# Masked attention kernel: row maxima transposed by one matmul, projections copied whole before they are rounded, another order and other banks at the end

## The chip, the cores and the metric

The kernel runs on one core of a Trainium2 chip. The time is the device time of one execution in microseconds (us); before the change the median of three runs is 873.33 us (873.18 to 873.39).

## What is computed

For each of 8 batches (1024 tokens, 256 channels, 4 heads of 64) the reference does one layer of attention over a graph, adds the input and normalises each token:

```python
q = split_heads(x @ Wq); k = split_heads(x @ Wk); v = split_heads(x @ Wv)
sim = jnp.einsum('bhid,bhjd->bhij', q, k) * scale
sim = jnp.where(adjacency_mask[:, None, :, :], sim, -jnp.finfo(sim.dtype).max)
attn = jax.nn.softmax(sim, axis=-1)
out = jnp.einsum('bhij,bhjd->bhid', attn, v)
out = out.transpose(0, 2, 1, 3).reshape(x.shape[0], x.shape[1], INNER)
x = _layernorm(x + (out @ Wo + bo), axis=-1)
```

All arrays are fp32; the mask is one byte per pair of tokens.

## The kernel before, in words

The work is 16 steps `s`: a batch `b` and a pair of heads `pp`. Each step has 8 blocks `n`; a block is one half of the queries (`f = n // 4`, 512 of them) against two tiles of 128 keys (`a` = 0, 1). For each block and `a`, "scores" (`scores`, L385 and L391) makes two banks of PSUM, one for each head: three matmuls on rounded parts (fp32r) and one that subtracts the row's maximum. VectorE (DVE) adds the mask in place (`mask`, L598), ScalarE (ACT) takes the exponential into `probs` (`exp`, L760) and sets the bank free, GpSimd (POOL) adds up `probs` (L948, L951), and "att" (`attend_tile`, L403) multiplies `probs` with the values into `ot_ps`, two further banks, one for each half of the queries. The step's row maxima are found a step ahead: "max" (`maxima`) makes products of the upper parts alone (L420), and DVE adds the other mask and reduces (L607). After blocks 3 and 7 the maxima of 512 queries stand as columns in `m`. "mt" (`rows`, L427) transposes them by two fp32 matmuls with the identity, one for each half of the array's columns, into one bank; DVE spreads the result into `mrow` (L622), which the scores of the next half step read.

"prj" projects queries or keys for the step after next (`project`, L452) into one bank. ACT then reads that bank twice: `high_part` (L790) writes the rounded upper part into `staged` (`hi`), `whole_part` (L798) the unrounded values into `plain`; the second sets the bank free (`prj_out`). POOL subtracts the two into the lower part (`low_part`, L936, which reads and writes `staged`). "v" (L464) makes values, "o" the output projection (`output`, L490), to which DVE adds the residual (L640); "l" (L482) sums `psums` over the keys, from which ACT (L812, L782, L784, L779) and POOL (L911 `ratio`, L916 `exact`) make the reciprocal in `rsum`. `normalise` (DVE, L634) multiplies a finished half of `ot_ps` with it and writes `ot`.

Two things set the order. The function `phase_order` writes out by hand, for each block, which steps follow one another; each engine runs through the same list and takes from it what is its own. And six banks of PSUM (`all_banks`) are dealt out in turn: `BankRing.take` gives a step the next one or two banks, and TensorE (PE) waits until the bank's last holder has let go of it (`bank_free`: ACT's exponential for scores, ACT's `prj_out` for a projection, DVE's reduction for maxima). A step that is absent skips its turn.

The transposition before the change:

```python
for half in COLUMNS:
    last = nc.tensor.matmul(bank[half, 0:P], m[:, half], ident[:], start=True, stop=True)
```

The end is written out apart (from L559). The last half step's row sums are not left to POOL alone: PE multiplies the `probs` of blocks 5, 6 and 7 with a column of ones (L572, L578), in two banks of 256 queries each, takes the first output projection between them, and ends with the other three (L490). The two sum banks come from the ring:

```python
first, = take("o", 0, B, 0)
banks = [take("l", 1, B, 0)[0], take("l", 1, B, 0)[0]]
```

Of the kernel before, what the change touches and what calls it, by code (L numbers as in the profile page):

```python
# [26 lines left out]
def phase_order(pp, first=False, last=False):  # L27

    extra = {
        0: {0: [("v", 3), ("split", 0)], 1: [("o", 0)], 2: [("prj", (0, 2))], 3: [("prj", (1, 2))], 4: [("o", 1), ("split", 1)], 5: [("o", 2)],
            6: [("prj", (2, 2)), ("conv", 0)], 7: [("prj", (3, 2))]},
        1: {0: [("prj", (0, 2)), ("dev", 0)], 1: [("o", 3)], 2: [("prj", (1, 2)), ("conv", 1)], 3: [("prj", (2, 2)), ("scale", 0)],
            4: [("prj", (3, 2)), ("scale", 2), ("dev", 1)], 5: [("v", 0), ("conv", 2)], 6: [("v", 1), ("scale", 4)],
            7: [("v", 2), ("scale", 6), ("conv", 3)]},
    }[pp]
    after = {0: {0: [("norm", 0)], 4: [("norm", 1)], 5: [("st", 0)], 6: [("st", 1)], 7: [("agg", 0)]},  # L40
             1: {0: [("norm", 0)], 1: [("st", 2)], 2: [("st", 3)], 4: [("norm", 1), ("agg", 1)]}}[pp]
    if first:

        extra = {0: [("v", 1), ("conv", 3)], 1: [("v", 2), ("split_w", 0)], 2: [("v", 3), ("split", 0)], 4: [("prj", (0, 2)), ("split", 1)],
                 5: [("prj", (1, 2))], 6: [("prj", (2, 2)), ("conv", 0)], 7: [("prj", (3, 2))]}
        after = {}
    if last:

        extra = {0: {0: [("v", 3)], 1: [("o", 0)], 4: [("o", 1)], 5: [("o", 2)], 6: [("o", 3)], 7: [("dev", 0)]},
                 1: {2: [("dev", 1), ("scale", 0)], 3: [("scale", 2)], 4: [("scale", 4)], 5: [("scale", 6)]}}[pp]  # L50
        after = {0: {0: [("norm", 0)], 4: [("norm", 1)], 5: [("st", 0)], 6: [("st", 1), ("agg", 0)], 7: [("st", 2)]},
                 1: {0: [("norm", 0)], 1: [("st", 3), ("agg", 1)], 4: [("norm", 1)]}}[pp]
    blocks = []
    for n in range(8):
        order = [("mt", 0)] if first and n == 0 else []
        attention = [("att", n - 1)] if n else [("att_before", 7)]
        if n % 4 == 3:
            order += [("max", (n, 0)), ("max", (n, 1))] + attention + [("s", (n, 0)), ("s", (n, 1)), ("mt", n // 4 + 1)]
        else:
            order += [("max", (n, 0)), ("s", (n, 0)), ("s", (n, 1)), ("max", (n, 1))] + attention  # L60
        order += after.get(n, [])
        if n % 4 == 1:
            order.append(("l", 0 if n > 4 else 1))
        order += extra.get(n, [])
        if n % 4 == 2:
            order.append(("newton", 0 if n > 4 else 1))
        blocks.append(order)
    return blocks
# [51 lines left out]
def masked_attention_residual_norm(nc, xt, x, adj, adjt, wq, wk, wv, wo, bo, out):  # L120
# [18 lines left out]
    with ExitStack() as ctx:  # L139
# [225 lines left out]
        def _(pe):  # L365
# [57 lines left out]
            def rows(s, f, bank):  # L423

                pe.wait_ge(S["m_done"], n_half(s, f) * 2)
                for half in COLUMNS:
                    last = nc.tensor.matmul(bank[half, 0:P], m[:, half], ident[:], start=True, stop=True)  # L427
                last.then_inc(S["mt_full"], 1)

            def first_project(pp, k, bank, late=None):  # L430

# [125 lines left out]


            end = 2 * B - 1  # L559
            first, = take("o", 0, B, 0)  # L560
            banks = [take("l", 1, B, 0)[0], take("l", 1, B, 0)[0]]
            parts = [probs[n % RING][:, :, a] for n in (5, 6, 7) for a in range(2)]
            for n, part in enumerate(parts[:5] + [psums[:, :, 1]]):
                if n == 4:
                    pe.wait_ge(S["n_done"], n_half(end, 0))
                    output(0, first)
                    attend_tile(end, T - 1, 0)
                if n == 5:
                    pe.wait_ge(S["sum_done"], n_sum(end, 4))
                for c in range(2):  # L570
                    for h in range(2):
                        nc.tensor.matmul(banks[c][h * DH:(h + 1) * DH, 0:HALF // 2], ones[:], part[:, h, c * HALF // 2:(c + 1) * HALF // 2],  # L572
                                         start=n == 0, stop=False)
            pe.wait_ge(S["p_ready"], n_unit(end, T - 1, 1, 1))
            for c in range(2):
                qs = slice(c * HALF // 2, (c + 1) * HALF // 2)
                for h in range(2):
                    last = nc.tensor.matmul(banks[c][h * DH:(h + 1) * DH, 0:HALF // 2], ones[:], parts[5][:, h, qs],  # L578
                                            start=False, stop=True)
                last.then_inc(S["l_full"], 1)  # L580
            attend_tile(end, T - 1, 1).then_inc(S["pv_done"], 1)
# [7 lines left out]
        def _(dve):  # L589
# [82 lines left out]
            def body(b, par, first, last):  # L672
                for pp in range(2):
                    s = b * 2 + pp
                    for kind, idx in steps_of(b, pp):
                        if not present(kind, idx, pp, first, last):
                            ring.skip(kind)
                            continue
                        banks = [bank for bank, _ in ring.take(kind, idx, b, pp)] if kind in BANKS_OF else []
                        if kind == "s":  # L680
                            if last and pp == 1 and idx == (7, 0):
                                normalise(s, 0)
                            mask(s, *idx, banks)
                        elif kind == "max":
                            maxima(*max_of(s, idx[0]), idx[1], banks)
                        elif kind == "mt":
                            rows(s, idx, banks[0])
                        elif kind == "norm":
                            normalise(s - 1, idx)
                        elif kind == "o":  # L690
                            residual(b - 1, idx, banks[0])
                        elif kind == "st":
                            statistics(b - 1, idx)
                        elif kind == "agg":
                            aggregate(b - 1, slice(idx * T // 2, (idx + 1) * T // 2))
# [18 lines left out]
                    maxima(0, idx[0] - 4, idx[1], banks)  # L714
            drive(body)

            out_banks = [ring.take("o", 0, B, 0)[0][0]]
            sum_banks = [ring.take("l", 1, B, 0)[0][0] for c in range(2)]
            out_banks += [ring.take("o", c, B, 0)[0][0] for c in range(1, 4)]
            residual(B - 1, 0, out_banks[0])  # L720
            statistics(B - 1, 0)
            quarters = [slice(HALF, HALF + HALF // 2), slice(HALF + HALF // 2, N)]
            dve.wait_ge(S["l_full"], n_half(2 * B - 1, 1))
            nc.vector.reciprocal(rsum[:, quarters[0]], sum_banks[0][:, 0:HALF // 2]).then_inc(S["half_done"], 1)
            dve.wait_ge(S["half_done"], 1)
            dve.wait_ge(S["pv_done"], n_tile(2 * B - 1, T - 1))
            dve.wait_ge(S["o_full"], n_four(B - 2, 3))
# [15 lines left out]
        def _(act):  # L743
# [42 lines left out]
            def high_part(s, k, bank):  # L786
# [3 lines left out]
                nc.scalar.activation(hi[s % 3][which][:, f * HALF:(f + 1) * HALF], bank[:], ACT.Copy,  # L790
                                     scale=1.0 if which else 1.0 / BIG).then_inc(S["hi_done"], 1)

            def whole_part(s, k, bank):

                which, f = UNITS[k]
                if s > 0:
                    act.wait_ge(S["lo_done"], n_prj(s - 1, k))
                nc.scalar.activation(plain[:, which, f * HALF:(f + 1) * HALF], bank[:], ACT.Copy,  # L798
                                     scale=1.0 if which else 1.0 / BIG).then_inc(S["prj_out"], 1)
# [29 lines left out]
            def body(b, par, first, last):  # L829
                for pp in range(2):  # L830
                    s = b * 2 + pp
                    for kind, idx in steps_of(b, pp):
# [17 lines left out]
                        elif kind == "s":  # L850
                            exp(s, *idx, banks)
                        elif kind == "prj":
                            high_part(s + idx[1], idx[0], banks[0])
                            whole_part(s + idx[1], idx[0], banks[0])
                        elif kind == "v":
                            values(b + pp, idx, banks[0])
                        elif kind == "l":
                            row_sums(s - idx, idx, banks[0])
                        elif kind == "dev":
                            deviation(b - 1, slice(idx * T // 2, (idx + 1) * T // 2), n_half(b - 1, idx))  # L860
                        elif kind == "scale":
                            scale(b - 1, slice(idx, idx + 2))
# [16 lines left out]
                elif kind == "v":  # L879
                    values(0, idx, banks[0])  # L880
            drive(body)
            ring.take("o", 0, B, 0)
            _, (bank, _) = [ring.take("l", 1, B, 0)[0] for c in range(2)]
            quarter = slice(HALF + HALF // 2, N)
            act.wait_ge(S["l_full"], n_half(2 * B - 1, 1) + 1)
            nc.scalar.copy(sums[:, quarter], bank[:, 0:HALF // 2]).then_inc(S["l_copied"], 1)
            act.wait_ge(S["l_copied"], n_half(2 * B - 1, 1))
# [8 lines left out]
        def _(pool):  # L896
# [83 lines left out]
            def body(b, par, first, last):  # L980
                for pp in range(2):
                    s = b * 2 + pp
                    for n, block in enumerate(blocks_of(b, pp)):
# [24 lines left out]
                            exact(n_half(s - f, f), queries)  # L1008
                        if (pp, n) == (0, 3) and not first:
                            add_bias(b - 1, 1)  # L1010
                        if (pp, n) == (1, 5 if last else 7):
                            add_bias(b, 0)
                if last:
                    add_bias(b, 1)
# [37 lines left out]
```

## Time and profile before

| | |
|---|---|
| median of 3 runs | 873.33 us |
| the profiled execution, whole | 873.75 us |
| its span, first to last instruction | 872.0 us |
| PE busy | 850.8 us (98%) |
| DVE busy | 748.0 us (86%) |
| ACT busy | 564.5 us (65%) |
| POOL busy | 771.2 us (88%) |
| granted TensorE clock, share of full speed | 0.997 |

The profiled execution is 1.75 us longer than its span and 0.42 us over the median. PE's busy time is modelled at a matmul's end: a matmul that begins late behind a wait may stand beside its forerunner's modelled end without a gap, so a busy PE can still be a waiting one. Start times are what to read.

### The profile page before, as it was taken

To read this page: it belongs to the slowest core of one execution; us is meant where nothing else is said; L and a number is where in the kernel's file an instruction comes from. 1 tells how busy PE (TensorE), PEld (TensorE's weight loads), DVE (VectorE), ACT (ScalarE), POOL (GpSimd) and SP (SyncE) were. 2 spreads that over 40 slices of the span, in tenths; PEclk is the share of its full clock that TensorE was granted. 3 is DMA by queue.
4 is the path that set the end of the run, shared out by engine and by line. 5 is a ranking of instruction groups with operands and counts; after the bars stand their busy time and mean duration, and the time that the engine had idled before them with its cause. 6 is when DMAs were issued, how large, how long until landed. Compare 5 with 4: busy or idle time off the path is not lost.

```text
span 872.0 us, 15297 instructions
## 1 busy us (share of the span) xinstructions
PE 850.8 (98%) x5222; PEld 469.8 (54%) x5222; DVE 748.0 (86%) x1844; ACT 564.5 (65%) x944; POOL 771.2 (88%) x495
## 2 busy tenths in 40 slices
PE   8999999999999999999999999999999999999885
PEld 4555555555655556555565555555555555645444
DVE  4788888999889988899889998899888999899955
ACT  5766675567756687566865667756685567754562
POOL 3699989989999899998999989999999989987871
PEclk9999999999999999999999999999999999999998
DMA  6121021000311014010230102300032000300031
GB/s 198 38 96 38 13 68 54 25 13 26 128 55 37 1 60 126 22 37 1 85 122 1 37 2 85 121 25 14 1 115 68 1 13 25 121 1 2 0 98 48
DMA packets 40540, 44.10 MB, mean 51 GB/s; under 512 B 1937, under 2 KB 36369, under 8 KB 40465
## 3 DMA queue, kind: packets, MB, share of 16 engines
q1 hardware_dynamic: 39920, 42.87, 15.0%
q8 instruction: 43, 0.70, 0.3%
q10 hardware_dynamic: 544, 0.26, 0.1%
q14 instruction: 33, 0.26, 0.1%
HBM read 34.73 MB, written 8.39 MB: 49 GB/s over the span
## 4 chain that ended last, share of the span: by engine, by line
PE 91%; DVE 4%; ACT 3%; POOL 1%; issue 1%; DVEq 0%; POOLq 0%; ACTq 0%
PE ot_ps L403 25%; PE ps L385 21%; PE ps L452 10%; PE ps L420 10%; PE ps L391 6%; PE ps L490 6%; PE ps L464 5%; PE ps L482 3%; ACT probs L760 2%; PE ps L437 2%; DVE ps L598 2%; DVE ps L607 1%; PE ps L427 1%; PE ps L474 1%; PE ps L572 1%
## 5 line engine op out<-in xcount | busy, mean ns | idle before, releaser
L951 POOL TENSOR_TENSOR psums<-psums,probs 128x1024 f32<-128x1024 f32 x186 | 443.4, 2384 | 35.4 <-ACT probs L760 22.8
L760 ACT ACTIVATE probs<-ps 128x512 f32<-128x512 f32 x512 | 293.0, 598 | 200.7 <-DVE ps L598 192.8
L607 DVE CUSTOM_DVE_ANT_0 ps<-ps,mask_n 128x512 f32<-128x512 f32 x512 | 342.0, 716 | 62.0 <-PE ps L420 52.9
L598 DVE SCALAR_TENSOR_TENSOR ps<-mask_t,ps 128x512 f32<-128x512 uint8 x512 | 321.3, 696 | 12.4 <-PE ps L391 12.3
L403 PE MATMUL ot_ps<-probs,v_sb 128*64 128x512 f32 x1024 | 248.3, 605 | 0.0
L385 PE MATMUL ps<-staged 64*128 64x512 f32 x1536 | 231.2, 404 | 4.5 <-ACT probs L760 4.3
L385 PEld LDWEIGHTS ps<-staged 64*128 64x128 f32 x1536 | 142.2, 185 | 67.6 <-DVE mx L607 29.9
L403 PEld LDWEIGHTS ot_ps<-probs,v_sb 128*64 128x64 f32 x1024 | 62.2, 136 | 113.3 <-issue 109.5
L420 PE MATMUL ps<-staged 64*128 64x512 f32 x512 | 115.2, 459 | 4.1 <-ACT staged L790 1.5
L391 PE MATMUL ps<-mrow,sel 64*128 64x512 f32 x512 | 104.5, 394 | 0.0
L936 POOL TENSOR_TENSOR staged<-plain,staged 128x512 fp32r<-128x512 f32 x64 | 82.3, 1287 | 16.2 <-ACT plain L798 16.2
L420 PEld LDWEIGHTS ps<-staged 64*128 64x128 f32 x512 | 48.5, 184 | 66.0 <-issue 29.0
L948 POOL TENSOR_TENSOR psums<-probs 128x1024 f32<-128x1024 f32 x32 | 76.9, 2403 | 3.5 <-ACT probs L760 3.5
L607 DVE DVE_READ_ACCUMULATOR2_ANT mx<- 128x1 f32 x512 | 72.5, 142 | 0.0
L790 ACT ACTIVATE staged<-ps 128x512 fp32r<-128x512 f32 x64 | 38.2, 597 | 52.1 <-PE ps L452 42.1
L911 POOL TENSOR_TENSOR sums<-sums,rsum 128x512 f32<-128x512 f32 (+1 forms) x32 | 40.9, 1280 | 24.1 <-ACT rsum L784 23.8
L751 ACT ACTIVATE mask_n<-adj_u 128x2048 bf16<-128x2048 uint8 x32 | 61.1, 1911 | 0.0
L490 PE MATMUL ps<-wo,ot 128*64 128x256 f32 x512 | 60.5, 379 | 0.0
L391 PEld LDWEIGHTS ps<-mrow,sel 64*128 64x128 f32 x512 | 50.8, 185 | 8.3
L490 PEld LDWEIGHTS ps<-wo,ot 128*64 128x64 f32 x512 | 37.6, 137 | 30.1 <-issue 16.8
L640 DVE TENSOR_TENSOR y<-ps,y 128x512 f32<-128x512 f32 x32 | 22.0, 688 | 31.5 <-PE ps L490 31.5
L916 POOL TENSOR_TENSOR rsum<-rsum,sums 128x512 f32<-128x512 f32 (+1 forms) x32 | 40.7, 1271 | 0.6 <-ACT sums L779 0.6
(93 smaller groups left out, 788.6 us busy)
## 6 DMA issues: line engine op xcount, KB each, us to landing
adj_u<-in_adj_dram SPq DMA_DIRECT2D x32, 256.0 KB, 4.4
mask_t<-in_adjt_dram SPq DMA_DIRECT2D x32, 256.0 KB, 3.2
y<-in_x_dram SPq DMA_DIRECT2D x16, 512.0 KB, 3.9
xt_sb<-in_xt_dram SPq DMA_DIRECT2D x15, 512.0 KB, 3.6
out_dram<-y SPq DMA_DIRECT2D x15, 512.0 KB, 2.9
xt_sb<-in_xt_dram SPq DMA_DIRECT2D x2, 256.0 KB, 3.6
out_dram<-y SPq DMA_DIRECT2D x2, 256.0 KB, 3.0
wv<-in_wv_dram SPq DMA_DIRECT2D x1, 256.0 KB, 6.0
```

The source lines that it names most:

```text
L385: nc.tensor.matmul(banks[h][:], keys[own, js], queries[own, fs], start=keys is hi[r][1] and queries is hi[r][0], stop=False)
L391: nc.tensor.matmul(banks[h][:], sel[own], mrow[own], start=False, stop=True).then_inc(S["st_full"], 1)
L403: last = nc.tensor.matmul(ot_ps[h * DH:(h + 1) * DH, f], v_sb[:, j, c:c + DH], probs[n % RING][:, h, a], start=(j == 0), stop=(j == T - 1))
L420: nc.tensor.matmul(banks[h][:], hi[r][0][own, i * P:(i + 1) * P], hi[r][1][own, a * HALF:(a + 1) * HALF], start=True, stop=True).then_inc( ...
L452: last = nc.tensor.matmul(bank[:], weights[:, kt, pp * P:(pp + 1) * P], tokens[:, kt, f * HALF:(f + 1) * HALF], start=weights is wh and to ...
L490: last = nc.tensor.matmul(bank[half, t * D:(t + 1) * D], ot[:, kt, i * P + half.start:i * P + half.stop], w_sb[3][:, kt, :], start=(kt == ...
L598: nc.vector.scalar_tensor_tensor(out=banks[h][:], in0=mask_t[:, j, f * HALF:(f + 1) * HALF], scalar=-1.0, in1=banks[h][:], op0=ALU.add, op ...
L607: nc.vector.tensor_tensor_reduce(out=banks[h][:], in0=banks[h][:], in1=mask_n[:, i, a * HALF:(a + 1) * HALF], scale=1.0, scalar=-3.0e38, o ...
L760: nc.scalar.activation(probs[n % RING][:, h, a], banks[h][:], ACT.Exp, scale=SCALE * BIG).then_inc(S["p_ready"], 1)
L936: nc.gpsimd.tensor_tensor(out=lo[s % 3][which][:, fs], in0=plain[:, which, fs], in1=hi[s % 3][which][:, fs].bitcast(F32), op=ALU.subtract) ...
L948: nc.gpsimd.tensor_tensor(out=psums[:, :, f], in0=both[:, :, 0], in1=both[:, :, 1], op=ALU.add).then_inc(S["sum_done"], 1)
L951: nc.gpsimd.tensor_tensor(out=psums[:, :, f], in0=psums[:, :, f], in1=both[:, :, a], op=ALU.add).then_inc(S["sum_done"], 1)
```

## The change

Five edits.

1. `rows` transposes the maxima by one matmul with all 128 columns of `m` in place of two with 64 each.
2. For each projection in the steps (not in the opening, the list `PROLOGUE`) ACT first copies the bank whole into `plain`, which sets the bank free, and then rounds `plain` into `hi`, from SBUF, after a wait for its own copy.
3. In the last step's block 7, PE, DVE and ACT do the scores ahead of the attention of block 6. DVE's `normalise` of the first half moves from ahead of block 7's masks to behind them.
4. Of the two banks for the last row sums, the first is now the first half of `ot_ps`, which is free once `normalise` has read it; PE waits for that before the first of these matmuls. One bank is taken from the ring in place of two, and the output projection's bank is taken later.
5. POOL adds the bias to the last batch's first half (L956) one block later.

```diff
         attention = [("att", n - 1)] if n else [("att_before", 7)]
-        if n % 4 == 3:
+        if last and pp == 1 and n == 7:
+            order += [("s", (n, 0)), ("s", (n, 1))] + attention
+        elif n % 4 == 3:
...
-                for half in COLUMNS:
-                    last = nc.tensor.matmul(bank[half, 0:P], m[:, half], ident[:], start=True, stop=True)
-                last.then_inc(S["mt_full"], 1)
+                nc.tensor.matmul(bank[:, 0:P], m[:], ident[:], start=True, stop=True).then_inc(S["mt_full"], 1)
...
-            first, = take("o", 0, B, 0)
-            banks = [take("l", 1, B, 0)[0], take("l", 1, B, 0)[0]]
+            pe.wait_ge(S["n_done"], n_half(end, 0))
+            sums_at = [ot_ps[:, 0, 0:HALF // 2], take("l", 1, B, 0)[0][:, 0:HALF // 2]]
...
                 if n == 4:
-                    pe.wait_ge(S["n_done"], n_half(end, 0))
-                    output(0, first)
+                    bank, = take("o", 0, B, 0)
+                    output(0, bank)
...
                         if kind == "s":
-                            if last and pp == 1 and idx == (7, 0):
+                            mask(s, *idx, banks)
+                            if last and pp == 1 and idx == (7, 1):
                                 normalise(s, 0)
-                            mask(s, *idx, banks)
...
+            def rounded_part(s, k):
+
+                which, f = UNITS[k]
+                fs = slice(f * HALF, (f + 1) * HALF)
+                act.wait_ge(S["prj_out"], n_prj(s, k))
+                nc.scalar.copy(hi[s % 3][which][:, fs], plain[:, which, fs]).then_inc(S["hi_done"], 1)
+
             def whole_part(s, k, bank):
 
                 which, f = UNITS[k]
+                act.wait_ge(S["prj_full"], n_prj(s, k))
...
                         elif kind == "prj":
-                            high_part(s + idx[1], idx[0], banks[0])
                             whole_part(s + idx[1], idx[0], banks[0])
+                            rounded_part(s + idx[1], idx[0])
...
-                        if (pp, n) == (1, 5 if last else 7):
+                        if (pp, n) == (1, 6 if last else 7):
                             add_bias(b, 0)
```

How the order moves on ACT, around a projection of batch 5 (`staged` is where `hi` lies; L760 and L758 are the exponential). Before:

```order
L760 ACTIVATE probs<-ps 128x512 x4
L790 ACTIVATE staged<-ps 128x512
L798 ACTIVATE plain<-ps 128x512
L826 ACTIVATE y<-y,shift,rstd 128x256 x2
L818 ACTIVATE near<-mv,eps 128x4
```

And now:

```order
L758 ACTIVATE probs<-ps 128x512 x4
L804 ACTIVATE plain<-ps 128x512
L796 CAST staged<-plain 128x512
L832 ACTIVATE y<-y,shift,rstd 128x256 x2
L824 ACTIVATE near<-mv,eps 128x4
```

The bank is read once and first; the rounding reads `plain` and stands second.

On PE, at the end of the last step, from the scores of block 6 on (`ones` in the operands marks a row sum). Before:

```order
L385 MATMUL ps<-staged 128x512 x6
L391 MATMUL ps<-mrow,sel 128x512 x2
L403 MATMUL ot_ps<-probs,v_sb 64x512 x8
L385 MATMUL ps<-staged 128x512 x6
L391 MATMUL ps<-mrow,sel 128x512 x2
L385 MATMUL ps<-staged 128x512 x6
L391 MATMUL ps<-mrow,sel 128x512 x2
L572 MATMUL ps<-probs,ones 64x256 x16
L490 MATMUL ps<-wo,ot 64x256 x8
```

And now:

```order
L393 MATMUL ps<-mrow,sel 128x512 x2
L405 MATMUL ot_ps<-probs,v_sb 64x512 x4
L387 MATMUL ps<-staged 128x512 x6
L393 MATMUL ps<-mrow,sel 128x512 x2
L387 MATMUL ps<-staged 128x512 x6
L393 MATMUL ps<-mrow,sel 128x512 x2
L405 MATMUL ot_ps<-probs,v_sb 64x512 x4
L572 MATMUL ot_ps<-probs,ones 64x256 x2
L572 MATMUL ps<-probs,ones 64x256 x2
```

The last scores stand between the two attentions, and the sums go in turn to `ot_ps` and to a ring bank.

On DVE at the same place, from the masks of block 6 on. Before:

```order
L598 SCALAR_TENSOR_TENSOR ps<-mask_t,ps 128x512 x8
L634 TENSOR_TENSOR ot<-ot_ps,rsum 128x512
L598 SCALAR_TENSOR_TENSOR ps<-mask_t,ps 128x512 x4
L640 TENSOR_TENSOR y<-ps,y 128x512
L646 BN_STATS stats<-y 128x6 x2
```

And now:

```order
L597 SCALAR_TENSOR_TENSOR ps<-mask_t,ps 128x512 x12
L633 TENSOR_TENSOR ot<-ot_ps,rsum 128x512
L639 TENSOR_TENSOR y<-ps,y 128x512
L645 BN_STATS stats<-y 128x6 x2
```

The product with `rsum` has moved behind the last four masks.

## Rows read from the trace of the kernel before

**Rows 1.** Windows: a steady stretch of two steps (busy us of each engine, clock, DMA).

```profile
150.78:255.10 104.32, 104.32 (x642) 58.11 (x640) 92.49 (x228) 70.58 (x118) 98.12 (x63) 1.00 0.16 51
```

**Rows 2.** Timeline, 307 to 312 us (start, duration, engine, instructions) [idle before <-releaser].

```profile
307.20 2.49 DVE L598 SCALAR_TENSOR_TENSOR ps<-mask_t,ps 128x512 f32<-128x512 uint8 x4 [0.24 <-PE ps L391]
...
308.01 2.31 ACT L760 ACTIVATE probs<-ps 128x512 f32<-128x512 f32 x4 [0.96 <-POOL psums L951]
308.02 0.44 PE L427 MATMUL ps<-ident,m 128*64 128x128 f32 x4
308.39 0.74 PE L452 MATMUL ps<-x_hi,wk_hi 128*128 128x512 f32 x2
...
309.99 0.51 PE L420 MATMUL ps<-staged 64*128 64x512 f32 x2
...
310.42 0.97 PE L385 MATMUL ps<-staged 64*128 64x512 f32 x6
...
310.69 0.61 ACT L798 ACTIVATE plain<-ps 128x512 f32<-128x512 f32 x1
...
311.44 0.96 PE L385 MATMUL ps<-staged 64*128 64x512 f32 x6
```

**Rows 3.** Timeline: a block whose scores' banks were free, from 297.22 us.

```profile
297.22 0.50 PE L420 MATMUL ps<-staged 64*128 64x512 f32 x2
297.56 0.86 PE L385 MATMUL ps<-staged 64*128 64x512 f32 x6
...
298.49 0.85 PE L385 MATMUL ps<-staged 64*128 64x512 f32 x6
```

**Rows 4.** Timeline: both scores of a block that follows values, from 336.39 us.

```profile
336.39 0.96 PE L385 MATMUL ps<-staged 64*128 64x512 f32 x6
...
337.38 0.89 PE L385 MATMUL ps<-staged 64*128 64x512 f32 x6
```

**Rows 5.** Timeline: both scores of a block, the second behind a projection's bank.

```profile
290.41 0.86 PE L385 MATMUL ps<-staged 64*128 64x512 f32 x6
...
291.42 0.95 PE L385 MATMUL ps<-staged 64*128 64x512 f32 x6
```

**Rows 6.** Groups of instructions by line (count, busy us, mean ns, idle before).

```profile
L530 PE MATMUL ps<-psums 128*128 128x128 f32 x18 | 4.2, 430 | 1.0 <-POOL psums L897 1.0
L774 ACT CAST wq_hi<-wq 128x512 fp32r<-128x512 f32 x1 | 0.6, 626 | 0.0
```

**Rows 7.** Timeline of PE: attention ahead of scores, and ahead of row sums.

```profile
799.63 1.94 PE L403 MATMUL ot_ps<-probs,v_sb 128*64 128x512 f32 x8
801.50 0.96 PE L385 MATMUL ps<-staged 64*128 64x512 f32 x6
...
814.02 1.94 PE L403 MATMUL ot_ps<-probs,v_sb 128*64 128x512 f32 x8
815.79 1.03 PE L482 MATMUL ps<-psums,ones 128*64 128x512 f32 x4
```

**Rows 8.** Timeline: the first transposition.

```profile
26.40 0.39 PE L427 MATMUL ps<-ident,m 128*64 128x128 f32 x4
...
26.83 0.69 DVE L622 TENSOR_TENSOR mrow<-ps,place 72x512 fp32r<-72x512 f32 x1 [3.83 <-PE ps L427]
```

**Rows 9.** Timeline of the end, from 837.99 us.

```profile
837.99 0.96 PE L385 MATMUL ps<-staged 64*128 64x512 f32 x6
...
839.22 2.49 DVE L598 SCALAR_TENSOR_TENSOR ps<-mask_t,ps 128x512 f32<-128x512 uint8 x4 [2.32 <-PE ps L391]
...
840.08 3.98 PE L403 MATMUL ot_ps<-probs,v_sb 128*64 128x512 f32 x16
...
840.91 2.03 ACT L760 ACTIVATE probs<-ps 128x512 f32<-128x512 f32 x4
...
845.08 0.69 DVE L634 TENSOR_TENSOR ot<-ot_ps,rsum 128x512 f32<-128x512 f32 x1 [3.38 <-POOL rsum L916]
...
847.75 3.67 PE L572 MATMUL ps<-probs,ones 128*64 128x256 f32 x32 [1.61 <-ACT probs L760]
```

More of the change, by code:

```diff
@@ L571, in _ @@
                     for h in range(2):
-                        nc.tensor.matmul(banks[c][h * DH:(h + 1) * DH, 0:HALF // 2], ones[:], part[:, h, c * HALF // 2:(c + 1) * HALF // 2],
+                        nc.tensor.matmul(sums_at[c][h * DH:(h + 1) * DH], ones[:], part[:, h, c * HALF // 2:(c + 1) * HALF // 2],
                                          start=n == 0, stop=False)
@@ L575, in _ @@
             for c in range(2):
-                qs = slice(c * HALF // 2, (c + 1) * HALF // 2)
                 for h in range(2):
-                    last = nc.tensor.matmul(banks[c][h * DH:(h + 1) * DH, 0:HALF // 2], ones[:], parts[5][:, h, qs],
+                    last = nc.tensor.matmul(sums_at[c][h * DH:(h + 1) * DH], ones[:], parts[5][:, h, c * HALF // 2:(c + 1) * HALF // 2],
                                             start=False, stop=True)
@@ L715, in _ @@
             drive(body)
-            out_banks = [ring.take("o", 0, B, 0)[0][0]]
-            sum_banks = [ring.take("l", 1, B, 0)[0][0] for c in range(2)]
-            out_banks += [ring.take("o", c, B, 0)[0][0] for c in range(1, 4)]
+            ring.take("l", 1, B, 0)
+            out_banks = [ring.take("o", c, B, 0)[0][0] for c in range(4)]
             residual(B - 1, 0, out_banks[0])
@@ L723, in _ @@
             dve.wait_ge(S["l_full"], n_half(2 * B - 1, 1))
-            nc.vector.reciprocal(rsum[:, quarters[0]], sum_banks[0][:, 0:HALF // 2]).then_inc(S["half_done"], 1)
+            nc.vector.reciprocal(rsum[:, quarters[0]], ot_ps[:, 0, 0:HALF // 2]).then_inc(S["half_done"], 1)
             dve.wait_ge(S["half_done"], 1)
@@ L881, in _ @@
             drive(body)
-            ring.take("o", 0, B, 0)
-            _, (bank, _) = [ring.take("l", 1, B, 0)[0] for c in range(2)]
             quarter = slice(HALF + HALF // 2, N)
+            (bank, _), = ring.take("l", 1, B, 0)
             act.wait_ge(S["l_full"], n_half(2 * B - 1, 1) + 1)
```

## The prediction

> **What bounds the kernel now.** I read the windows first. In a steady stretch of two steps PE is busy for all 104.32 us, POOL for 98.1, DVE for 92.5, ACT for 70.6 [rows 1]. That calls PE the bound and promises that every matmul saved is time saved. The timeline says otherwise: the reader is to look at start times, since a matmul that stood waiting shows no gap behind its forerunner's modelled end.
>
> Two kinds of wait hide in that full PE. The first closes each half step. DVE's four masks of block 3 begin at 307.20, as soon as PE has made those scores; the four exponentials end at 308.01 + 2.31 = 310.32; the next block's first scores start at 310.42, 0.10 later [rows 2]. They take over the bank that the last exponential leaves. Between them and the maxima ahead of them lie 0.43 us (309.99 to 310.42), where a block with free banks takes 0.34 [rows 2, 3]. So PE waits there about 0.09, and what it did in between, the transposition and a projection, is cover. The same stands at 27 of the 32 transpositions, with 0.05 of wait where values follow instead; at four of the other five, near the two ends of the run, the wait is longer still.
>
> The second wait comes right after. The second scores of that block start at 311.44, 0.14 after ACT's second copy has let the projection's bank go (310.69 + 0.61 = 311.30) [rows 2]. From first scores to second this makes 1.02 us; after values, where the first also waited but the second did not, 0.99 [rows 4]; with free banks 0.93 [rows 3]; in blocks 1 and 5 of odd steps 1.01 behind such a bank [rows 5].
>
> **The change part by part.**
>
> *The transposition.* Its slot now is 0.37 us (308.02 to 308.39) [rows 2]. Of that the matmuls themselves are about 0.23: the row sums at the end, fp32 in the same shape but over 256 columns, make 8 pairs in 3.67 us (32 records), 0.46 a pair [rows 9], and 128 columns are half. What is left is a change of the array's shape: attention ahead of scores takes 1.87 us (799.63 to 801.50), ahead of row sums, which have its shape, 1.77 (814.02 to 815.79) [rows 7]; a change costs 0.10. Today the order is 64 rows, 64 columns, whole array: two changes. With one whole matmul it is two shapes and one change, and the next projection's weights can load early. Best case: 0.10 for the change and 0.06 for weights that needn't come late (0.99 against 0.93 above is what a late start costs), 0.16 saved. Worst case: the matmul costs what the opening's whole-array fp32 matmuls cost, 18 records in 4.2 us, so 0.47 each [rows 6], and a change behind it, 0.57: 0.20 lost. I take 0.1 saved, nearest to the shape rows.
>
> The Trainium skill (TensorEngine Tiling (Array Packing), Key Properties) says that changing the tiling mode drains the engine, though changing the tile does not; the trace agrees, 0.10 by rows 7. By that rule alone the edit would save 27 x 0.10 = 2.7 us.
>
> I cost it at nothing all the same: it lies inside the stretch whose end the exponential sets. Saved time makes PE's wait longer; the next projection ends sooner, but ACT is busy with exponentials until then. If that cover were gone, 27 x 0.16 = 4.3 us would show. Lost time is hidden for 0.09 or 0.05, then shows: 20 x 0.11 + 7 x 0.15 = 3.3 us at the worst. One transposition is uncovered. At 26.40 PE comes from column pairs, so it pays a change of shape it did not pay, and DVE waits for just this (3.83 us idle, ended by L427) [rows 8]: +0.10, and about as much again for weights twice as wide, **+0.2 us**, 0 to +0.3 as bounds.
>
> *The projection's bank.* The bank now goes after the first of two reads. Rows 2: ACT would set it free 0.48 us earlier (the two copies start that far apart), so at 310.8, and the second scores would start when PE is ready, 0.99 after the first. I count 36 such waits: 20 like rows 2, worth 1.02 - 0.99 = 0.03, and 16 like rows 5, worth 1.01 - 0.93 = 0.08. Each lies on the path, since PE then runs through attention to the next wait and DVE's residual waits for PE. 20 x 0.03 + 16 x 0.08 = 1.9: **-1.9 us**, bounds 0 and -3 (each worth 0.08).
>
> What it adds is on ACT: the rounding reads SBUF (0.63 against 0.61 [rows 2, 6]) and must wait for its own copy to end, so `hi` is ready about 0.2 us after both copies were before. ACT is idle for 34 of 104 us [rows 1], and all exponentials stay ahead of or well behind it; POOL, next in line, is busy with sums when the copies end and takes up its subtraction later than the rounding will be done. The maxima that read `hi` come most of a step later. Cost: nothing. With the cover gone it is 0.2 for each of 52 projections.
>
> *The end.* Now the sums start at 847.75, held up by the exponential of block 7, whose masks waited for `normalise`, which waited 3.38 us for POOL until 845.08 [rows 9]. After the change PE does attention 5 from 840.08, 1.87 us by rows 7, and is ready for block 7's scores at 841.95. Their banks are now those of block 6, whose second exponential ends about 841.96 (four from 840.91 in 2.03): start 842.08. Masks follow scores by 1.23 (837.99 to 839.22) at 0.60 each: 843.31 to 845.7. Then `normalise`, no longer waiting, since its input stands at 845.08: end 846.4. PE has meanwhile done the second scores (+1.03), and attention 6 from 844.2 to 845.9; it now waits for `normalise` and starts the sums at 846.5. **-1.2 us**, and the whole tail, one chain through PE, moves with it. Bounds: -1.8 if PE's own end (845.9) decided, 0 if `normalise` is held up elsewhere. The new queue: output 0, attention 7 and all sums stand behind that one wait. POOL's bias, moved behind `exact`, keeps clear of the path: the residual that needs it comes about 5 us later. The banks taken later have long been left by their exponentials.
>
> *Sum:* +0.2 - 1.9 - 1.2 = -2.9 us. Against the profiled execution 873.75 (span 872.0) that is 870.85; that execution is 0.42 over the median, so against 873.33 it is **870.4 us**.
>
> **The rivals.**
>
> 1. *The bank was not the wait.* If the second scores wait for something else that ends at the same time, the copies' order gives nothing: 873.3 + 0.2 - 1.2 = 872.3, no change that can be measured. For it: 0.14 after a release is a bit more than the 0.10 of the other wait. Against: the distance is 0.14 to 0.15 in all 36, whatever engine was busy beside it.
>
> 2. *PE's time counts in full,* as the busy share says: the transposition's 0.16 shows 27 times, 870.4 - 4.3 = 866.1. Against it stands 310.42 being 0.10 behind the exponential. This is also where the skill's rule on drains leads: with its 2.7 us the time would be 867.7.
>
> 3. *The tail keeps its time,* because `normalise` behind twelve masks ends later than reckoned: 870.4 + 1.2 = 871.6, on the border of what can be told.
>
> 4. *The whole-array transposition is dear* (0.57): 870.4 + 3.3 = 873.7, no change.
>
> 5. *Slower: ACT's longer pair comes ahead of exponentials that are due.* In odd steps a projection, two scalings of `y` and a deviation stand ahead of block 5's exponentials. If the dependent copy delayed them by more than their banks' slack, 0.2 for each of 52 projections would surface: 10.4 us, 873.3 - 1.0 + 10.4 = 882.7. It decides once an exponential is late by over 1.3 us against its bank's next use. ACT's 34 us of idle time [rows 1] speak against it.
>
> **How the numbers follow.** A measurement of this kernel can tell 0.2%, 1.75 us, from no change: below 871.6 is faster, above 875.1 slower. My forecast, 870.4, has 0.68 (its own range 869.3 to 871.5). Rival 1 has 0.12, rival 2 0.05, rival 3 0.07, rival 4 0.05, rival 5 0.03. Faster is 0.68 + 0.05 + half of rival 3 = 0.77; same 0.12 + 0.05 + 0.03 = 0.20; slower 0.03. The range 868.6 to 872.6 takes in rivals 1 and 3 and a bank gain of up to 3 us, and leaves out rivals 2, 4 and 5, 0.13.
>
> **What the changed profile would show.** The transposition as two records, its slot 0.22 to 0.32 us, and behind it the next scores still 0.10 after an exponential. The second scores 0.93 or 0.99 after the first, wherever they were 1.00 to 1.03. ACT's rounding starting when the whole copy ends. `normalise` at about 845.7 minus what was won before, the sums 0.1 after its end. I would be wrong if the half steps close sooner after their exponentials, if the distances between scores stay, or if the sums wait for anything but `normalise`.

## The result and the profile after

The changed kernel takes 867.83 us (median of 6 runs, 867.34 to 868.59), the kernel before beside it 873.36 us (6 runs, 873.18 to 874.43): ratio 0.9935, 95% interval 0.9922 to 0.9947. That is faster, by 5.5 us; 870.4 was forecast, and the range ended at 868.6. The granted clock of the two profiled executions hardly differs, 0.998 after and 0.997 before.

The page of the changed kernel, span, busy times and TensorE's clock:

```profile
span 866.2 us, 15229 instructions
...
PE 844.2 (97%) x5158; PEld 472.3 (55%) x5158; DVE 747.2 (86%) x1844; ACT 572.1 (66%) x944; POOL 771.2 (89%) x495
...
PEclk9999999999999999999999999999999999999999
```

The windows, over the same stretch as [rows 1]:

```profile
150.78:255.10 104.32, 103.98 (x636) 58.79 (x635) 92.99 (x230) 71.95 (x120) 98.38 (x63) 1.00 0.16 51
```

The span is 5.8 us shorter, and the windows hardly show it: PE is still busy for 103.98 of 104.32 us. As before, start times are what to read. The timeline of the half step that [rows 2] show, in the changed kernel (PEld are the loads of weights):

```profile
306.11 2.31 ACT L758 ACTIVATE probs<-ps 128x512 f32<-128x512 f32 x4 [0.80 <-POOL psums L956]
306.13 0.30 PEld L428 LDWEIGHTS ps<-ident,m 128*128 128x128 f32 x2 [0.37 <-issue]
306.13 0.49 PE L428 MATMUL ps<-ident,m 128*128 128x128 f32 x2
306.35 0.30 PEld L452 LDWEIGHTS ps<-x_hi,wk_hi 128*128 128x128 f32 x2
306.38 0.71 PE L452 MATMUL ps<-x_hi,wk_hi 128*128 128x512 f32 x2
...
307.94 0.51 PE L422 MATMUL ps<-staged 64*128 64x512 f32 x2
308.32 0.59 ACT L804 ACTIVATE plain<-ps 128x512 f32<-128x512 f32 x1
...
308.52 0.96 PE L387 MATMUL ps<-staged 64*128 64x512 f32 x6
...
308.94 0.62 ACT L796 CAST staged<-plain 128x512 fp32r<-128x512 f32 x1
...
309.52 0.89 PE L387 MATMUL ps<-staged 64*128 64x512 f32 x6
...
310.44 0.42 PE L422 MATMUL ps<-staged 64*128 64x512 f32 x2
```

- The transposition is two records, and its slot is 0.25 us (306.13 to 306.38), where it was 0.37 [rows 2]. The exponentials end at 306.11 + 2.31 = 308.42, and the next first scores start at 308.52, still 0.10 later. The distance from maxima to scores has grown from 0.43 to 0.58, while the distance from the transposition to these scores is as before (308.52 - 306.13 = 2.39 against 2.40): what the transposition saves, PE waits.
- The bank goes at 308.32 + 0.59 = 308.91; the second scores start at 309.52, long after, and 1.00 behind the first (1.02 before).
- From the second scores to the maxima behind them it is 0.92. This distance the prediction never looked at; before, it was 1.01 (311.44 to 312.45):

```profile
311.44 0.96 PE L385 MATMUL ps<-staged 64*128 64x512 f32 x6
...
312.45 0.42 PE L420 MATMUL ps<-staged 64*128 64x512 f32 x2
```

### The profile page after: what moved, and what is told of

The parts are those of the page before. It is cut to its first block, busy times and chain, and to the rows that moved or that the text cites. A ratio compares the mean times of both kernels' runs of the same rounds, so it can differ in the third digit from the quotient of the medians.

```text
span 866.2 us, 15229 instructions
## 1 busy us (share of the span) xinstructions
PE 844.2 (97%) x5158; PEld 472.3 (55%) x5158; DVE 747.2 (86%) x1844; ACT 572.1 (66%) x944; POOL 771.2 (89%) x495
## 4 chain that ended last, share of the span: by engine, by line
PE 89%; DVE 5%; ACT 4%; issue 1%; POOL 0%; DVEq 0%; ACTq 0%; POOLq 0%
PE ot_ps L405 26%; PE ps L387 20%; PE ps L422 10%; PE ps L452 9%; PE ps L393 6%; PE ps L490 6%; PE ps L464 5%; ACT probs L758 3%; PE ps L482 3%; DVE ps L597 2%; PE ps L437 2%; DVE ps L606 1%; PE ps L428 1%; PE ps L474 1%; PE ps L530 0%
## 5 line engine op out<-in xcount | busy, mean ns | idle before, releaser
L956 POOL TENSOR_TENSOR psums<-psums,probs 128x1024 f32<-128x1024 f32 x186 | 443.1, 2382 | 32.6 <-ACT probs L758 20.0
L758 ACT ACTIVATE probs<-ps 128x512 f32<-128x512 f32 x512 | 293.0, 597 | 186.3 <-DVE ps L597 173.4
L387 PEld LDWEIGHTS ps<-staged 64*128 64x128 f32 x1536 | 145.2, 185 | 63.9 <-DVE mx L606 25.5
L422 PEld LDWEIGHTS ps<-staged 64*128 64x128 f32 x512 | 48.6, 184 | 67.4 <-issue 28.2
L804 ACT ACTIVATE plain<-ps 128x512 f32<-128x512 f32 x64 | 38.1, 595 | 42.8 <-PE ps L452 42.8
```

Of the source, the lines that this page charges most:

```text
L387: nc.tensor.matmul(banks[h][:], keys[own, js], queries[own, fs], start=keys is hi[r][1] and queries is hi[r][0], stop=False)
L422: nc.tensor.matmul(banks[h][:], hi[r][0][own, i * P:(i + 1) * P], hi[r][1][own, a * HALF:(a + 1) * HALF], start=True, stop=True).then_inc( ...
L758: nc.scalar.activation(probs[n % RING][:, h, a], banks[h][:], ACT.Exp, scale=SCALE * BIG).then_inc(S["p_ready"], 1)
L956: nc.gpsimd.tensor_tensor(out=psums[:, :, f], in0=psums[:, :, f], in1=both[:, :, a], op=ALU.add).then_inc(S["sum_done"], 1)
```

## Where the bank term was too small

The kernel before, the block of [rows 5], with ACT and the weight loads (PEld) beside PE:

```profile
290.68 0.59 ACT L798 ACTIVATE plain<-ps 128x512 f32<-128x512 f32 x1
...
291.38 0.56 PEld L385 LDWEIGHTS ps<-staged 64*128 64x128 f32 x6 [0.32 <-DVE mx L607]
...
292.42 0.42 PE L420 MATMUL ps<-staged 64*128 64x512 f32 x2
```

The same block after the change:

```profile
288.44 0.60 ACT L804 ACTIVATE plain<-ps 128x512 f32<-128x512 f32 x1 [1.39 <-PE ps L452]
...
288.67 0.86 PE L387 MATMUL ps<-staged 64*128 64x512 f32 x6
...
289.37 0.65 PEld L387 LDWEIGHTS ps<-staged 64*128 64x128 f32 x6
...
289.60 0.85 PE L387 MATMUL ps<-staged 64*128 64x512 f32 x6
...
290.53 0.40 PE L422 MATMUL ps<-staged 64*128 64x512 f32 x2
```

Before, ACT lets the bank go at 291.27, the first load of weights begins at 291.38, and the first matmul starts at 291.42 [rows 5], 0.04 behind the beginning of that load; the six records take 0.95 and the next maxima come 1.00 later. After, the load begins 0.23 ahead of the matmul, the six records take 0.85, and the maxima come 0.93 later. So a bank that is late costs twice: once as the late start (1.01 to 0.93 us), and once more in the group that starts late (1.00 to 0.93). The prediction priced the first alone.

I summed both distances over all 36 waits, from PE's start times in the two traces. Earlier starts give 1.93 us, where the forecast had 1.9. Shorter groups give 2.71 us, which the forecast lacks.

PE's start times also show where in the group the time goes: at its beginning. The matmuls run in pairs, one for each of the two attention heads. Before, the second pair starts 0.31 us behind the first, in the changed kernel 0.23 (medians of all 36 places); from the second pair to the next maxima it is 0.70 in both.

The Trainium skill (TensorE: Matmul & The Clock Gate, Step-by-step: what each phase is for) says that PE pulls weight loads ahead of matmuls in flight, when their rows of the array don't conflict or the load goes to the background weight buffer. The trace agrees for a free bank, with a lead of 0.23 us. Behind a wait the lead is 0.04: in this program the wait for a bank stands ahead of the group's weight loads too.

## The experiments

Theory A: the scores behind a projection wait for its bank and then run slow on late weights; the transposition lies beside the exponential. Theory B, for the transposition: PE's busy time counts; for the bank (e2, e10): a wait costs its late start alone. Two more are named where they arise: C, that the end holds what the prediction missed (e3), and D, that the second scores wait for something else (e5).

**One part at a time.** e1 has edit 1 alone, e2 edit 2 alone, e3 edits 3 to 5 alone, e4 all but edit 1. The diffs are the hunks shown ahead of the prediction.

> The kernel before with the one-matmul transposition alone. Theory A (the 27 transpositions of the steady part lie inside the stretch that the last exponential closes; the gain of the changed kernel came from the projections' banks): 873.4 us, within 0.5 us of before; in the profile the transposition's slot falls from 0.37 to about 0.24 us, and the maxima-to-scores distance behind it grows from 0.42 to about 0.58. Theory B (PE's time counts in full, and made up what the prediction missed): 27 x 0.12 = 3.2 us less, 870.1.

> The kernel before with the projections' whole copy first and the rounding behind it, alone. Theory A: a waited start costs twice, once as the late start (0.03 or 0.08) and once more as weights that load late inside the group (0.07), so 20 x 0.10 + 15 x 0.15 + 0.36 for one longer wait = 4.6 us less at the most; I expect 4.3 less, 869.1. Theory B: the waits are worth only their late start, 1.9 us less, 871.5.

> The kernel before with the end's edits alone (last block's scores first, sums in the free half of ot_ps and one ring bank, bias one block later). Theories A and B both: 1.3 us less, 872.1, since sums start 0.1 after normalise and the rest of the end only shifts. A third theory, C, that the end holds what the prediction missed: 3.9 us less, 869.5.

> The changed kernel with the old two-matmul transposition. Theory A: the changed kernel's time within 0.5 us, 867.8. Theory B: 2.6 to 3.2 us above it, 870.4 to 871.0.

| run | us | before beside it | ratio, 95% interval |
|---|---|---|---|
| e1, transposition alone | 874.09 | 874.10 | 0.9999 [0.9991, 1.0008] |
| e2, bank alone | 869.38 | 874.10 | 0.9944 [0.9932, 0.9957] |
| e3, end alone | 872.38 | 874.10 | 0.9982 [0.9973, 0.9991] |
| e4, all but transposition | 867.83 | 874.10 | 0.9929 [0.9916, 0.9941] |

e2 gains 4.7 us, where theory A gave 4.3 and B 1.9; e3 gains 1.7, where A and B gave 1.3 and C 3.9. The parts add up: 0.0 - 4.7 - 1.7 = -6.4, and together, without the transposition, -6.3. All five edits gained 5.5 in a run of their own. The kernel before took 873.36, 873.76, 874.10 and 874.28 us in the four sets of runs, so totals of different sets compare only to about 0.9 us. The transposition is worth nothing in either company: e1 equals the kernel before beside it, and from the first attention (34 us) to attention 5 of the last step PE's starts are 801.2 us apart in e4 and 801.1 in the changed kernel. The timeline of e1 shows where its gain goes, slot 0.25 (307.72 to 307.97), and 0.58 from maxima to scores:

```profile
307.72 0.49 PE L426 MATMUL ps<-ident,m 128*128 128x128 f32 x2
307.97 0.71 PE L450 MATMUL ps<-x_hi,wk_hi 128*128 128x512 f32 x2
...
309.54 0.51 PE L420 MATMUL ps<-staged 64*128 64x512 f32 x2
310.12 0.96 PE L385 MATMUL ps<-staged 64*128 64x512 f32 x6
```

Over the stretch from 34 to 790 us, the slots lose 3.4 us in e1 and the waits behind the maxima grow by 4.1 (the projection or values between them are shorter by the rest): all of it is given back.

**More work for ACT, between or behind its two copies** (both from the kernel before; the small copy of one column writes a buffer that nobody reads):

```diff
 high_part(s + idx[1], idx[0], banks[0])
+at = n_prj(s + idx[1], idx[0])
+nc.scalar.copy(idle[:, at:at + 1], two[:])      # e5: here
 whole_part(s + idx[1], idx[0], banks[0])
+                                                # e6: here instead
```

> The kernel before with one more instruction on ACT for each projection in the steps: a copy of one column into a spare buffer, between the rounded and the whole copy. It lets the bank go later by the spacing of that small copy, which I take for 0.1 to 0.2 us. Theory A (the bank's release is what the second scores wait for): 36 x 0.1 to 0.2 = 3.6 to 7 us more than before, 877.5 to 881. Rival D (they wait for something that ends at the same time by chance): within 1 us of before.

> The same small copy behind both copies of the projection, after the bank is free. Theory A: within 0.7 us of before, 874. A rival by which ACT's own time, not the bank, is what counts: as much more as with the copy between.

e5 took 876.42 us against 873.76, ratio 1.0034 [1.0022, 1.0046]; e6 873.62 against 873.76, 1.0002 [0.9992, 1.0011]. In e5's timeline the bank goes 0.94 behind the first scores (0.86 before), and the second scores start 0.15 behind it, 1.09 behind the first:

```profile
291.66 0.86 PE L386 MATMUL ps<-staged 64*128 64x512 f32 x6
...
291.92 0.18 ACT L856 COPY idle<-two 128x1 f32<-128x1 f32 x1
292.00 0.60 ACT L799 ACTIVATE plain<-ps 128x512 f32<-128x512 f32 x1
...
292.75 0.96 PE L386 MATMUL ps<-staged 64*128 64x512 f32 x6
...
293.75 0.43 PE L421 MATMUL ps<-staged 64*128 64x512 f32 x2
```

The 36 starts are 3.2 us later in sum, 0.09 each; the profiled spans differ by 3.4 us and the medians by 2.7. Theory A had expected 877.5 to 881, since I took the small copy for 0.1 to 0.2 us. The same time behind the copies costs nothing: the release is what counts, not ACT's load, and rival D (no more than 1 us) falls. The group's length stays at 1.00, as it should once its weights are late anyway; e5 prices the start alone.

**Late weights without a late start.** e10 is e2 with a copy of 150, 260 or 370 columns on ACT ahead of the whole copy, so that the bank goes later, yet still ahead of the matmul's own time (the waits that go with this copy, for the projection and for the copy before it, are left out here):

```diff
+nc.scalar.copy(idle[:, 0:370], w_sb[2][:].rearrange("p k n -> p (k n)")[:, 0:370])
 whole_part(s + idx[1], idx[0], banks[0])
```

> Only the change of the projection's bank, with an ACT copy of 150 columns into a buffer that nobody reads ahead of the whole copy: each bank goes about 0.21 us later than in the run with the bank's edit alone (about 0.35 us ahead of the second scores' start in place of 0.56). Theory A (a waited start costs twice, since the weights of the next group can't be loaded until the bank is free; needs about 0.34 us between release and start): no or nearly no cost, first to second scores 1.00 at gates and 0.925 in the other blocks, second scores to maxima 0.93, total 869.4 to 870.0. Theory B (a wait costs only the start's own delay): the same, 869.4.

> As before, with 260 columns: each bank goes about 0.30 us later, about 0.26 us ahead of the natural start of the second scores. Theory A (late weights): though the bank is free before the matmul could have started, its weights are late: the group's own length (second scores to next maxima) goes from 0.93 towards 0.97 and the start is late by some hundredths in the blocks with the shorter distance; total 870.5 to 872. Theory B (only the start's delay counts): the release is still ahead of the start, nothing is lost, 869.4.

> As before, with 370 columns: each bank goes about 0.39 us later, about 0.17 us ahead of the natural start of the second scores. Theory A (late weights): second scores to next maxima 0.97 to 1.00, first to second scores up by 0.03 to 0.06 where they were 0.925; total 872 to 873.5. Theory B (only the start's delay counts, release to start 0.14): release is ahead of the start by more than that, nothing or under 0.5 us lost, 869.4 to 869.9.

Distances are medians in the blocks like [rows 5], from start times; the last two columns are changes against before, in us, summed over the 36 places. The kernel before beside e2 took 874.10 us:

| kernel | total us | release to start | first to second scores | second scores to maxima | 36 starts | 36 groups |
|---|---|---|---|---|---|---|
| before | 874.28 | 0.14 | 1.00 | 1.00 | | |
| 370 columns | 871.31 | 0.16 | 0.93 | 0.99 | -1.6 | -1.5 |
| 260 columns | 869.42 | 0.25 | 0.93 | 0.93 | -1.6 | -2.4 |
| 150 columns | 870.02 | 0.34 | 0.92 | 0.93 | -1.9 | -2.5 |
| e2, none | 869.38 | 0.56 | 0.93 | 0.93 | -1.9 | -2.6 |

The timeline of the run with 370 columns:

```profile
289.67 0.85 PE L386 MATMUL ps<-staged 64*128 64x512 f32 x6
...
289.85 0.59 ACT L807 ACTIVATE plain<-ps 128x512 f32<-128x512 f32 x1
...
290.56 0.55 PEld L386 LDWEIGHTS ps<-staged 64*128 64x128 f32 x6 [0.23 <-issue]
...
290.60 0.94 PE L386 MATMUL ps<-staged 64*128 64x512 f32 x6
...
291.59 0.41 PE L421 MATMUL ps<-staged 64*128 64x512 f32 x2
```

The second scores start 0.93 behind the first, as with a free bank, but the load of their weights begins only 0.04 ahead, and the group takes 0.99. This is the second cost almost alone, and the kernel is slower: 871.31 against 869.42. Of these 1.9 us the 36 groups hold 1.0; from the first attention to attention 5 of the last step the trace is 1.4 longer, and the rest lies ahead of 34 us. Theory A had expected more, 872 to 873.5, with later starts and slow groups behind the gates too; theory B had expected at most 869.9.

The beginning of the group follows the lead of its weights (medians again): with the load 0.03 us ahead (before) the second pair starts 0.31 behind the first, with 0.05 (370 columns) 0.29, with 0.10 (370 columns, behind a gate) and more 0.23 to 0.24. In all these cases where the load was held up it begins 0.11 us after the release. Theory A had its threshold too high: I reckoned that 0.34 from release to start was needed, and 0.25 still costs nothing in the group, so the 260 columns came out at 869.4 where 870.5 to 872 was expected. In the blocks behind a gate (where the first scores wait for an exponential, as in [rows 2]) the 370 columns leave 0.21, and the group keeps 0.93. In this kernel the bank must therefore go somewhere between 0.16 and 0.21 us ahead of the start, or earlier. (The 150 columns' total is 0.6 above the 260 columns'. All of it lies ahead of the first attention, at 34.99 against 34.40 us; from there to attention 5 of the last step both take 801.3.)

**The cover of the transposition.** The changed kernel with the transposition issued twice (e7) and five times (e8):

```diff
-nc.tensor.matmul(bank[:, 0:P], m[:], ident[:], start=True, stop=True).then_inc(S["mt_full"], 1)
+for again in range(2):                          # e8: range(5)
+    last = nc.tensor.matmul(bank[:, 0:P], m[:], ident[:], start=True, stop=True)
+last.then_inc(S["mt_full"], 1)
```

> The changed kernel with the transposition of the maxima issued twice (one extra 128-column fp32 matmul in each of 32 places, about 0.22 us, so the slot goes from 0.24 to about 0.46). Theory A (the slot lies beside the exponential that sets when the next scores may start; the cover is about 0.24 us there, and 0.20 where values follow): the extra matmul takes from PE's wait and hardly shows: distance from maxima to the next scores down from 0.58 to about 0.36, total 867.8 to 868.8. Theory B (PE's busy time counts in full): 32 x 0.22 = 7 us more, total 874.8.

> The changed kernel with the one-matmul transposition issued five times over (the result is the same). Each further one costs PE about 0.22 us. Theory A: 0.24 us of each stretch is cover (maxima to scores 0.58 against 0.34), or 0.20 where values follow, so 4 x 0.22 - 0.24 = 0.64 shows 27 times, 17 us, plus 0.9 each at the first transposition: 885 to 886. Theory B (all of PE's time counts): 4 x 0.22 x 32 = 28 us, 896.

e7 took 868.03 us (before beside it 874.28, ratio 0.9929 [0.9914, 0.9944]), the changed kernel itself 867.83: slot 0.47, maxima to scores 0.36 (medians). A matmul of 0.22 us more at each transposition is free, where theory B had given 874.8. e8 took 884.88 against 873.76, 1.0130 [1.0116, 1.0144]: slot 1.14, distance 0.34, that of a block with free banks. Its timeline:

```profile
312.58 1.38 PE L429 MATMUL ps<-ident,m 128*128 128x128 f32 x10
313.72 0.71 PE L454 MATMUL ps<-x_hi,wk_hi 128*128 128x512 f32 x2
...
315.29 0.50 PE L422 MATMUL ps<-staged 64*128 64x512 f32 x2
315.63 0.86 PE L387 MATMUL ps<-staged 64*128 64x512 f32 x6
```

Its 0.89 a place above the changed kernel is more than the cover of 0.24, and, as the first scores no longer wait, their group is 0.07 shorter: (0.89 - 0.24 - 0.07) x 27 is 15.7 us, and the first transposition, which nothing covers, adds 0.9, so 16.6 of the 17 measured. At the other four places near the two ends the wait behind the transposition takes it up. Theory A had given 885 to 886, theory B 896.

**The end, another way.** The last row sums both in ring banks, as before, with the new order kept; PE then waits for `normalise` only ahead of the first output projection (e9):

```diff
-pe.wait_ge(S["n_done"], n_half(end, 0))
-sums_at = [ot_ps[:, 0, 0:HALF // 2], take("l", 1, B, 0)[0][:, 0:HALF // 2]]
+sums_at = [take("l", 1, B, 0)[0][:, 0:HALF // 2] for c in range(2)]
...
+                    pe.wait_ge(S["n_done"], n_half(end, 0))
...
```

DVE and ACT read these sums from the two ring banks accordingly.

> The changed kernel with both banks of the last sums taken from the ring again, so that they don't wait for normalise; PE waits for it only ahead of the first output projection. Theory A (the changed kernel's end is held up by normalise, from 841.3 to 841.9): 0.5 us less than the changed kernel, 867.3, with the sums starting right behind attention 6. A rival, that the end is set by a chain which doesn't pass the start of the sums: 867.8 as before.

The changed kernel's timeline at the end, from attention 5, as in [rows 9]:

```profile
835.52 1.94 PE L405 MATMUL ot_ps<-probs,v_sb 128*64 128x512 f32 x8
...
837.55 0.97 PE L387 MATMUL ps<-staged 64*128 64x512 f32 x6
...
838.75 2.49 DVE L597 SCALAR_TENSOR_TENSOR ps<-mask_t,ps 128x512 f32<-128x512 uint8 x4 [1.60 <-PE ps L393]
...
839.65 1.94 PE L405 MATMUL ot_ps<-probs,v_sb 128*64 128x512 f32 x8
...
841.15 0.68 DVE L633 TENSOR_TENSOR ot<-ot_ps,rsum 128x512 f32<-128x512 f32 x1
...
841.89 0.65 PE L572 MATMUL ot_ps<-probs,ones 128*64 128x256 f32 x4 [0.30 <-DVE ot L633]
```

And that of e9:

```profile
835.83 1.94 PE L405 MATMUL ot_ps<-probs,v_sb 128*64 128x512 f32 x8
...
841.73 3.62 PE L572 MATMUL ps<-probs,ones 128*64 128x256 f32 x32
```

From attention 5 to the sums it is 6.37 us in the changed kernel and 5.90 in e9; the wait for `normalise` is gone, and 0.47 with it. From attention 5 to the end of the span it is 30.65 and 30.14. In the whole time this can't be told from nothing: e9 takes 867.71 us (867.3 was expected), ratio 0.9933 [0.9921, 0.9946], the changed kernel 867.83 with 0.9935. It is the version to keep, if by the profile alone.

## Why the prediction was wrong in size

The sign and the places of the parts held; one term of the sum was mis-sized, and it carries nearly the whole miss.

- **The projection's bank, the step that failed.** The term took each of the 36 waits for its late start alone, 0.03 at 20 places and 0.08 at 16: -1.9 us, bounds 0 and -3. The waits were the right ones, and their late starts were worth 1.93; that this meets the 1.9 so closely is partly luck, since 0.3 of it came from a single place at 65 us that the term did not have. What a waited group loses in its own length was left out: 2.7 us more, so about 4.6 for the term, where e2 alone measured 4.7. Per place that is 0.11 at a gate (1.025 to 1.003, and 1.009 to 0.925), 0.15 in the other blocks, and once 0.37: at 65 us ACT was late, and the second scores came 1.24 behind the first. The upper bound of 3 was one cost, 0.08, times 36, so it could not hold a second one. A number stood there that might have warned: I took "0.99 against 0.93" as the price of late weights for first scores, and did not apply it to the second scores, for which [rows 2, 5] give no next start. Before, from 65.12 on:

```profile
63.88 0.86 PE L385 MATMUL ps<-staged 64*128 64x512 f32 x6
...
65.12 0.97 PE L385 MATMUL ps<-staged 64*128 64x512 f32 x6
...
66.11 0.44 PE L420 MATMUL ps<-staged 64*128 64x512 f32 x2
```

- **ACT's side.** The rounding took 0.62 (0.63 forecast) and ended 1.04 behind the gate's scores, where before both copies had ended 0.88 behind them: `hi` is ready 0.16 after that (0.2 forecast). The profile shows no instruction that waits for the rounding, and e2, which has this edit alone, is faster: rival 5 falls. e6 shows besides that ACT has room. The groups of the changed kernel:

```profile
L428 PE MATMUL ps<-ident,m 128*128 128x128 f32 x64 | 15.6, 326 | 0.0
...
L796 ACT CAST staged<-plain 128x512 fp32r<-128x512 f32 x56 | 34.8, 621 | 1.8
```

- **The transposition.** The slot saved 0.12 (0.1 taken) and the time nothing, as forecast (e1, e4). How much of the 0.12 is the change of shape and how much the earlier load of weights, no run separates. Rival 4, 0.57 a matmul, falls: one more costs 0.22. Rival 2 falls with it, and so does the time of 867.7 that the prediction worked out from the drain at a change of tiling mode, a rule of the Trainium skill (TensorEngine Tiling (Array Packing), Key Properties). The trace is in line with the rule, a slot 0.12 shorter with one change of shape less; e1 and e7 show that it is covered. That 867.7 is close to the measured time is chance.
- **The first transposition.** DVE started on it 0.53 us after PE (26.22 to 26.75), 0.43 before [rows 8]: +0.1, where +0.2 was taken.

```profile
26.22 0.49 PE L428 MATMUL ps<-ident,m 128*128 128x128 f32 x2
...
26.75 0.69 DVE L621 TENSOR_TENSOR mrow<-ps,place 72x512 fp32r<-72x512 f32 x1 [4.02 <-PE ps L428]
```

- **The end.** Attention 5 came 4.56 us earlier than before. Less that, `normalise` was forecast to start at 841.1 and the sums at 841.9; they did at 841.15 and 841.89. The sums moved by 5.86, so the end itself gave 1.3 (1.2 forecast). e3 measured 1.7 in the medians and 1.2 in the span. Rival 3 falls.
- **Rival 1** falls with e2 and e5.

In sum, +0.1 - 4.6 - 1.3 = -5.8, the change of the span (872.0 to 866.2). It closes to about 0.2 us and no better: the first transposition itself began 0.18 earlier than before (26.22 against 26.40), which no edit explains.

## What to carry to other kernels

Price a wait of TensorE by two distances, to the waiting group's start and from it to the next group's start: where the wait stands ahead of the weight loads the weights come late, and here the second part was larger than the first (2.7 against 1.9 us). Let a bank go with its first reader when a second can read the copy, and aim for the release 0.2 us or more ahead of the start, not just ahead of it. A saving that ends at another engine's gate is worth nothing until the gate moves (3.4 us of slots here, 0.0 in the time).

## What was not expected of the hardware

- A matmul group whose bank was free 0.16 us ahead of its start began in time and still ran 0.06 us longer (0.99 against 0.93); with 0.21 it did not. The loss is in its first step, from the first pair of matmuls to the second.
- Two whole-array matmuls of different types (fp32, then fp32r) change over without a gap that shows: the projection's first matmul starts 0.25 us behind the fp32 transposition (306.13 to 306.38), about what a second transposition costs (0.22).
- ACT's copy from PSUM to SBUF takes 595 ns, and its rounding from SBUF to SBUF of the same 128x512 takes 621.

It stays open whether the weights could be loaded ahead of the wait for the bank, with the wait at the first matmul; it wasn't tried. The 0.2 us that the release needs are 0.11 from the end of ACT's copy to the load of the weights (291.27 to 291.38) and between 0.05 and 0.10 by which the load must lead; what either consists of is open.
